# Decoder layer on eight cores: another order of the same steps on all five engines, and 8 instead of 21 filler turns on TensorE

### What does this kernel compute?

```python
def _L0_attn_ref(x, W_q, W_dkv, W_uk, W_uv, W_o, ln_gamma, ln_beta):
    q = heads(x @ W_q)
    lat = layernorm(x @ W_dkv) * ln_gamma + ln_beta
    k, v = heads(lat @ W_uk), heads(lat @ W_uv)
    q, k = apply_rope(q), apply_rope(k)
    return merge(softmax(causal(q @ k.T / sqrt(16))) @ v) @ W_o

def _L0_xattn_ref(query, key_in, value, w1, w2, w3, w4, b1, b2, b3, b4):
    q, k, v = heads(query @ w1.T + b1), heads(key_in @ w2.T + b2), heads(value @ w3.T + b3)
    return merge(softmax(q @ k.T / sqrt(16)) @ v) @ w4.T + b4

def _L0_ffn_ref(x, ...):
    shared = (silu(x @ shared_gate) * (x @ shared_up)) @ shared_down
    coef = top2(softmax(x @ router))                       # 8 experts
    routed = sum(coef[e] * ((silu(x @ gate[e]) * (x @ up[e])) @ down[e]) for e in range(8))
    return routed + shared

x = x + _L0_attn_ref(_layernorm(x), ...)                   # x: 128 sequences x 128 x 256
x = x + _L0_xattn_ref(_layernorm(x), ctx_1024, ctx_1024, ...)
x = x + _L0_ffn_ref(_layernorm(x), ...)
```

### Which lines change?

The strings of all five engines are replaced by others with the same number of each letter, except that TensorE's has 8 letters M where it had 21. No step, operand, buffer or wait is rewritten; the waits that depend on who used a bank before follow from the strings. Here are the first lines of the strings (block 0 and 1 for the most part); the rest of each is changed in the same manner, letter by letter, down to the last blocks.

```diff
     SYNC: (
-        "WIKWWUIWWIWWKKWIIIWWZWIXIUIIKKIXTFSSDIKIKCITSXSIDICFKKFITXSSKDCIIFIFTIXSSKDCFFKTXSISICKDFFSTKXDSCFFK"
-        "XDCFFGFG"),
+        "WIUWKWIWIWKKIWWIIWWKIWUXIIWIIXSTZSFDKCIIIKTSXIKKSDCFFSITKXISIDCFIFTKXSKSKIDCIFFITXSSICDFKFSKTXSCDFKF"
+        "XDCFFGFG"),
     POOL: (
-        "ZIKZIIIZZZZIIIKIZVUIVZIUVVUUIIIKXIIXIVUUVUVVUIIIIIIXIIIFKFFTITTTFFFIISFSSSFXIFFXFIITXFFFTTTFFFFFKSFS"
+        "ZZIIIKIZIIIKZZZZIUIVVUIVVZUUIIIXIVVIKUXUIUVVIUIIIIIXXIIIFFTFTITTFIFSSIFSSFFKIFFFXXITFFTIFFFTFTFFFSSI"
...
     SCALAR: (
-        "WWWIKZWWIWKIWIIWIWKWVUWVKUVIIUVUVIUWVIUKIXWWVIUXIVUVUVUWIVUAIVBIAUBBAIBTIBASTSBAIITXSAXSTKFFTFISFFKF"
+        "WWIWWKIWZIWWIIKKIWVUWIUVVKIVUWUVUIWVUIIKWVXUVIXUIVWVUUWVIBIUAIBAVUBAIBATBSIWABSTSIITXSATXKFFTFISFFFD"
...
     VECTOR: (
-        "IIWWWIIWWIIWIWKIIIWIWKIUVWVUIVKWIUVUIKIIVUVIUWIVUXIXVIXUIWVUXVIUVWUIIWABVIAVBIUAVIBUIBUIXAITBISIXTBS"
+        "IIWWIWIIWWIIIWIKIIWWKVUIVUIVWIVUIUKIIWVUWUVIKUVXIVUXIVWXIUVIUVXIUWIWBAIBIVAUIBAUVIBAVIUXIXBSITISBWTS"
...
     TENSOR: (
-        "MMMMMMMMIMIMIKMIMMMIMMMIKMMMIMIVUKVUVUIVVUUVKVIUUVUIVUVUVIUVIUIVIXVUVXUUIVVUUVVUUIVUAIBVUVAAUVBBIAAV"
+        "MMMIMMIIIMIKIMMKIIVUVUUVIVVUKVUVIVUUIUVUIVUVUKUVIVUIUVVXVUIVXUUVIVUVUIUABVBIBVUABAUIABUAVIABABVIUBAB"
...
-        "CDCDFCFFFCCDFCFFFFFGFGGGFFFFGFGGGGGFFFFFGFGGFFFGGGFGGGFFGGGGGFGFGGGFGGGFFGG"),
+        "CFFFFFGFFGGGFFFGFGGGGFFFFFGGGGFFFGGFGGFGGFFGGGFGGGFFGGGGGGFFGG"),
```

More of the change, by code:

```diff
@@ L233 @@
     SYNC: (
-        "WIKWWUIWWIWWKKWIIIWWZWIXIUIIKKIXTFSSDIKIKCITSXSIDICFKKFITXSSKDCIIFIFTIXSSKDCFFKTXSISICKDFFSTKXDSCFFK"
+        "WIUWKWIWIWKKIWWIIWWKIWUXIIWIIXSTZSFDKCIIIKTSXIKKSDCFFSITKXISIDCFIFTKXSKSKIDCIFFITXSSICDFKFSKTXSCDFKF"
         "XDCFFGFG"),
     POOL: (
-        "ZIKZIIIZZZZIIIKIZVUIVZIUVVUUIIIKXIIXIVUUVUVVUIIIIIIXIIIFKFFTITTTFFFIISFSSSFXIFFXFIITXFFFTTTFFFFFKSFS"
-        "SISIIFIFXFFIIFFFXFFFTTFTTFFFFFFSFSISSFIIKIXFIFIFFFFFFTTFFTTFFFFXFFFFSSSFSIIIFIXFFFXFFTFFKFFTTTFFFIFF"
-        "FFFSSSSFFXFXFFFKFFFTTTTFFFFFFFFFFSSSSFFXXFFFFFFFFFFFFFFFFFFFGFFFFGFFFGFGFFGGFGFFGGGGFGGGGFGFGFGG"),
+        "ZZIIIKIZIIIKZZZZIUIVVUIVVZUUIIIXIVVIKUXUIUVVIUIIIIIXXIIIFFTFTITTFIFSSIFSSFFKIFFFXXITFFTIFFFTFTFFFSSI"
@@ L240 @@
+        "SISFIIFXFFKFIFTFFFTXFIFTTFFFSFFFSFISSFIIFXIFIFFKFFFFIFTFFXFFTTFFTFSFFSSSFIIKIFIFXFFXFFFFFTFTFIFTTFFF"
+        "FFSFSSSFFXFFFXFFFKFTFFTFTTFFFFFSFSFSSFXFFFFFXFFFFFFFFFFFFFFFGFFFFGFFFGFFGGGFGFFGFGGGGFGGGFFGFGGG"),
     SCALAR: (
-        "WWWIKZWWIWKIWIIWIWKWVUWVKUVIIUVUVIUWVIUKIXWWVIUXIVUVUVUWIVUAIVBIAUBBAIBTIBASTSBAIITXSAXSTKFFTFISFFKF"
-        "DFTTFTTCFFITDSDFTDSFISDSTTSCTFFSCTCDCTIISCFFDXSTSXCTSFTFSFFTTKFFFKDICTSDSSDFSDDTSICFFTCIFFCDSTCFFTFS"
-        "IICFDFXTSFFSXFSTFCTSTFFKTFFFIFCTFFDSFSTSSDKIDSDCFCSIDFFCTCSFDCTFIFTFDTSFIFXTFFFSTXFTCFTSFFTFFSFFFTFK"
@@ L244 @@
-        "DCFSSISDTSDFDSCDDSCFFCTICFFISTTDFTFKFCSIITFSFXCFSFTXFTFFTSFTFFKFTFFFCTSFSDTSSTTSCFCTCSCFSFFFSTFCDFXD"
-        "FKDFFSDXFFSDTFTCDTFTSFFFFFTDFFFCKSDFTSSSDSCFDDCFFSCDCFFCFXFFCDXFFFFFFFFFFDFFCDDFFDDFCCDCCDFFCFCFFFFF"
-        "GGGFFGGFFGGGFFFGFGFFGGFGGGFGGGGGFFGGFG"),
-    VECTOR: (
-        "IIWWWIIWWIIWIWKIIIWIWKIUVWVUIVKWIUVUIKIIVUVIUWIVUXIXVIXUIWVUXVIUVWUIIWABVIAVBIUAVIBUIBUIXAITBISIXTBS"
[L249 to L253, removed]
@@ L254 @@
-    TENSOR: (
-        "MMMMMMMMIMIMIKMIMMMIMMMIKMMMIMIVUKVUVUIVVUUVKVIUUVUIVUVUVIUVIUIVIXVUVXUUIVVUUVVUUIVUAIBVUVAAUVBBIAAV"
[L256 to L261, removed]
-        "CDCDFCFFFCCDFCFFFFFGFGGGFFFFGFGGGGGFFFFFGFGGFFFGGGFGGGFFGGGGGFGFGGGFGGGFFGG"),
+        "WWIWWKIWZIWWIIKKIWVUWIUVVKIVUWUVUIWVUIIKWVXUVIXUIVWVUUWVIBIUAIBAVUBAIBATBSIWABSTSIITSXATXKFFTFISFFFD"
@@ new lines @@
+        "TFTTFCTSIFDTSFDSIDTSFFDTSKCTFCTDFITSCICSFTSFTSXCDTFFXTSTCFFKSFFTDFICDSDSFTSSDFFDSCTKCIFFTDSCIFCTSFCI"
+        "TIFDSXFTFSXTFCSFTFTSFKTFFFFFTCFSIFFDSTFSSDDKSCDFCIDSFCIFTDCFFTFSTTFFICISXSFTFDFTSFXCFTFTFKFTSFFFFCFK"
+        "FSTSDFSISTDCSFDDSCDTFICTFCSIFDFTCFTIFSFCIDFXTFFFXSFTFTSFTFTSFKFFTFCFDTFSTFSTSSTCSFCCTFSFFFTCSFDKCFDS"
+        "DFDSFXCDFFTFXFTSFDTFFTSFFTFFCSFDFSSFDSTDCSDKCFDFFDSCFCFCFXFCFXDFFFFFFFFFFDFFDFFDCDDFDCCCDCFCFFCFFFFG"
+        "FGGFFGGFFGFFGGFGGFGFFGFGGGFGGGFFGGFGGG"),
@@ new lines @@
+    VECTOR: (
+        "IIWWIWIIWWIIIWIKIIWWKVUIVUIVWIVUIUKIIWVUWUVIKUVXIVUXIVWXIUVIUVXIUWIWBAIBIVAUIBAUVIBAVIUXIXBSITISBWTS"
+        "ATXSAIBAXFTTFKISFKFFFDCDCDIDDCFICCFIIFTTTIFTITSITFSTSDTXSXSFXSCDFXSSICDFKDCDCDCFDCDKCTCIFFFIFTIFFFTS"
+        "TITSIDISFXTSXTTFXSFCSXCDFSSICFKCDFDCKDICFCCDFDTDIFTIFFIFITFSFSIFFSTXTITFXSFTDSTXCFDSFSXIFCSDFKDCCDFC"
+        "CFDCCDIDFKTIFFTFIFSTFISTIFFSTIXITFDCSTXFDTDFXSFXCSFSSCFDCDCDCFDDCCFTKTFTTFFTFTFSFFFSTSTKXFXSCFSXFDSF"
+        "CXDFSSCFDDCCDFCDCCFDDFTFFTFTKFSFFSFDSXKXCFXFCFDXFCDFCDDFDCDDFCFCCFFFDFDFFFCFCCDGFGGFGGGFFGFGGFFGGFGG"
+        "FGGFG"),
@@ new lines @@
+    TENSOR: (
+        "MMMIMMIIIMIKIMMKIIVUVUUVIVVUKVUVIVUUIUVUIVUVUKUVIVUIUVVXVUIVXUUVIVUVUIUABVBIBVUABAUIABUAVIABABVIUBAB"
+        "BISATBISITSAXTSABXATKFTKFFSFICDDFCDFFDCIDTFCFTFTFCTIFSDTSFDISTFDSTFFDTSITCDSTCFFFTSDIFCTSCFFTSCFDSTX"
+        "FTSFCXTDFFCTSFKFSCFDFDCDCTCDKTCDFIFTICDSDSFSDISFFFCDSTFCSTDCFSTDIFCFISFTCDSIFFTXCSFTFXFSFTCFKCSTFFTS"
+        "FFTFCDFDCKFDFFCTFCDFFCIDSTFFFDSTISFDSFIDCSTDFCDISFCSFFDSCTIFFFTFFTFSICDTFXSFFCTSXDFFTCFFSFDTFKTFFFTS"
+        "FFDCCFDCFFFCDKCFDFCFSTSDFISTFTSDICDSFTCSDFISDFFTCCSDIFTCIFTFDCISFTFFCDFFXFDTSFFFXFTFSFFTFFTCSTKDFSCD"
+        "FCFDCFDFCTFTDFFCTFSTSTFSFTSCSTFCSFCFSFKTFCSFTFFDSCFDFCDFDCSFXDFFDSFFTXFTFCFDSTFFFTDSCDFFDCFTCDFCFDFC"
+        "FSFFSDTKSTDSFFDCSDCTSFDFFFDSCKCDFSFCFCDFXFFCXFFFFFFDCFFFCFDFDFCDDFFFCDFFCFDFFFCDDDFDFCDCCDCFCFFFDCCF"
+        "CFFFFFGFFGGGFFFGFGGGGFFFFFGGGGFFFGGFGGFGGFFGGGFGGGFFGGGGGGFFGG"),
```

### Where does the old version spend its time?

The page is one execution under the profiler, slowest core; times in us unless marked ns, Lnnn a source line. Parts: engine busy times, 40 slices in busy tenths (PEclk is TensorE's granted clock), DMA queues, the critical chain, the costliest instruction groups (busy, mean ns, idle before and its releaser), DMA issues.

```text
span 470.1 us, 12746 instructions; the slowest of 8 cores (463.6 to 470.1 us)
## 1 busy us (share of the span) xinstructions
PE 415.2 (88%) x4902; PEld 347.1 (74%) x4902; DVE 354.7 (75%) x979; ACT 252.4 (54%) x569; POOL 230.7 (49%) x308
## 2 busy tenths in 40 slices
PE   6669878977999989999999989997899998879995
PEld 6558677755878867887788777885788777657884
DVE  3667899999678899888988898688667676576433
ACT  2535646663587367636854567546564642533432
POOL 3746656322665553656357524752364334412665
PEclk9788989999999999999999999999999999999999
DMA  7656235410521233121313005221510040002201
GB/s 195 168 146 188 69 98 128 139 46 26 178 80 35 64 95 117 32 81 55 114 64 92 26 2 126 63 65 47 148 36 4 25 134 25 3 24 91 90 3 46
DMA packets 43849, 37.20 MB, mean 79 GB/s; under 512 B 5644, under 2 KB 40844, under 8 KB 42764
## 3 DMA queue, kind: packets, MB, share of 16 engines
q1 hardware_dynamic: 43788, 36.38, 27.0%
HBM read 21.38 MB, written 2.16 MB: 50 GB/s over the span
## 4 chain that ended last, share of the span: by engine, by line
PE 39%; DVE 29%; POOL 9%; issue 8%; ACT 7%; DMA 3%; SPq 3%; POOLq 0%; DVEq 0%; ACTq 0%
PE gate_up_bank L1264 11%; PE down_bank L1264 7%; PE score_bank L1441 5%; PE setup_bank L1264 5%; DVE top_score L1163 4%; POOL hidden_c L814 3%; PE out_bank L1470 3%; DVE gated L1230 2%; POOL hidden_lo L819 2%; SPq L657 2%; ACT probs L936 2%; PE out_bank L1264 2%; DMA ctxT_in<-in_ctxT 2%; PE out_bank L1478 2%; DVE hidden L1240 1%
## 5 line engine op out<-in xcount | busy, mean ns | idle before, releaser
L819 POOL TENSOR_TENSOR hidden_lo<-hidden_c,hidden_hi 128x256 f16<-128x256 f32 x70 | 46.9, 671 | 69.7 <-ACT hidden_hi L971 69.6
L1163 DVE TENSOR_REDUCE top_score<-score_bank 128x4 f32<-128x512 f32 x102 | 68.6, 685 | 11.4 <-PE score_bank L1441 10.9
L1264 PE MATMUL gate_up_bank<-xT_hi_ffn,wide_hi 128*128 128x256 f16 x280 | 77.0, 275 | 0.0
L1264 PE MATMUL gate_up_bank<-xT_hi_ffn,wide_lo 128*128 128x256 f16 x280 | 76.8, 274 | 0.0
L1264 PE MATMUL gate_up_bank<-xT_lo_ffn,wide_hi 128*128 128x256 f16 x280 | 76.8, 274 | 0.0
L814 POOL TENSOR_TENSOR hidden_c<-hidden,coef_rows 128x256 f32<-128x256 f32 x56 | 40.7, 726 | 54.9 <-DVE hidden L1240 48.3
L936 ACT ACTIVATE probs<-score_bank 128x512 f32<-128x512 f32 x102 | 59.6, 598 | 14.5 <-PE score_bank L1441 14.0
L971 ACT CAST hidden_hi<-hidden_c 128x256 f16<-128x256 f32 x70 | 28.3, 404 | 55.4 <-POOL hidden_c L814 52.2
L1230 DVE SCALAR_TENSOR_TENSOR gated<-tanh_sb,gate_up_bank 128x256 f32<-128x256 f32 x70 | 29.2, 417 | 29.7 <-ACT tanh_sb L957 29.4
L786 POOL TENSOR_SCALAR_AFFINE_SELECT probs<-probs 128x512 f32<-128x512 f32 x64 | 40.3, 644 | 13.9 <-ACT probs L936 13.7
L957 ACT ACTIVATE tanh_sb<-gate_up_bank 128x256 f32<-128x256 f32 x70 | 26.8, 382 | 21.1 <-PE gate_up_bank L1264 20.2
(11 more groups left out here) (289 smaller groups left out, 1224.3 us busy)
## 6 DMA issues: line engine op xcount, KB each, us to landing
coef_rows<-coef_scratch_ffn SPq DMA_DIRECT2D x7, 1024.0 KB, 5.3
x_in<-in_x SPq DMA_DIRECT2D x8, 256.0 KB, 3.4
ctxT_in<-in_ctxT SPq DMA_DIRECT2D x16, 128.0 KB, 3.3
x_again<-in_x SPq DMA_DIRECT2D x8, 256.0 KB, 3.0
q_packed_selfo<-self_qk_hi SPq DMA_DIRECT2D x64, 32.0 KB
k_packed_selfo<-self_qk_hi SPq DMA_DIRECT2D x32, 64.0 KB, 2.4
k_packed_crosso<-cross_qk_hi SPq DMA_DIRECT2D x32, 64.0 KB, 3.1
q_packed_crosso<-cross_qk_hi SPq DMA_DIRECT2D x32, 64.0 KB, 2.4
```

Of the source, the lines that this page charges most:

```text
L819: nc.gpsimd.tensor_tensor(f.hidden_lo[:, n % 2, :], f.hidden_c[:, n % 2, :], f.hidden_hi[:, n % 2, :], ALU.subtract).then_inc(f.hidden_lo_ ...
L1163: nc.vector.reduce_max((top_prompt if b in PROMPT[z] else top_score)[s][:, heads:heads + HG], bank[:, :].rearrange("p (h k) -> p h k", h=H ...
L1264: last = mm(dst, a, b, start=(n == 1 and not opened), stop=(closes and n == 3 * len(pairs)), skip_group_check=True)
```

### How long did it take before?

| | before |
|---|---|
| time, median of 3 runs | 471.68 us (471.22 to 474.87) |
| span of the profiled execution, slowest core | 470.1 us |
| spans of the 8 cores | 463.6 to 470.1 us |
| TensorE matmul busy | 415.2 us, 88% |
| VectorE busy | 354.7 us, 75% |
| ScalarE busy | 252.4 us, 54% |
| GpSimd busy | 230.7 us, 49% |
| granted TensorE clock, mean of the slowest core | 0.977 |
| chain that ended last: PE, DVE, POOL, issue, ACT, DMA | 39%, 29%, 9%, 8%, 7%, 3% |

### What was predicted before the run?

The prediction took TensorE to bound the middle and block 0's way through the other engines and DMAs to pace the opening. It summed 471.7 - 2.3 (opening) - 1.4 (later idle time) = 468.0 us, range 460 to 477.

### Faster or slower?

New time over old: 1.0064, so slower.

| | before | after |
|---|---|---|
| time, median of 15 runs each, side by side | 473.47 us | 475.47 us |
| ratio after to before, 95% interval | | 1.0064 (1.0045 to 1.0083) |
| span of the profiled execution, slowest core | 470.1 us | 473.7 us |
| spans of the 8 cores | 463.6 to 470.1 us | 468.9 to 473.7 us |

Three of before's 15 runs and one of after's fell in a slower state with a lower clock and took 28 to 40 us longer; they count in the medians, but the ratio is of the other runs alone. The change made the kernel slower by 0.64%, some 3 us. The page after, slowest core: first the busy time, then busy shares and granted clock in 40 slices.

A forecast was written before the change was run, and what follows sets the result against it.

The forecast's parts named there:

- The 13 turns are worth 8.0 us of busy time and next to nothing in the end: TensorE's opening: 13 of 21 filler turns left out take 8.0 us of busy time, mostly filling gaps, counted as next to nothing.
- The new order brings the opening forward by 2.3 us, 0.8 us at the latent turn and 1.5 us at the rotary products: Block 0's opening: latent_turn and rotary 1 go ahead of the cross keys, bringing first scores 2.3 us earlier.
- TensorE bounds the middle: Outside the first 48 us: TensorE sets the pace, its matmuls leaving 42.2 us of 423 idle.
- 1.4 us of the later idle time are recovered: Behind the opening: the new strings recover 1.4 us, a thirtieth of 42.2 us idle, with uncertainty several times as large.
- The strongest way to the other side is the clock, 5 us in the opening, 477 us: Opening: fewer fillers leave another 10 us of work at half speed, costing about 5 us; slower by over 1%: chance 0.21.

### Why was the prediction wrong?

The forecast was 468.0 us, 0.8% faster than 471.7 us; the kernel became 0.64% slower (1.0045 to 1.0083), 475.5 us where the kernel before took 473.5 us in the same runs. That is inside the range of 460 to 477 us, but on the other side of no change.

The main cause of the measured outcome is the 13 filler turns left out, through TensorE's half clock. The new order with all 21 fillers took 1.0020 of before (0.9998 to 1.0041); the same order with 8 took 1.0064. The old order with 8 took 1.0125 (1.0104 to 1.0146). So the fillers are worth 0.4 points in the new order and 1.25 in the old one, and the new order by itself 0.2 points, which the interval does not tell from nothing. That is the time of the slowest core, which is the metric. The mean core tells it otherwise: over the runs that the ratios are formed of, its span was 467.6 us in the kernel before, 470.2 us in the new order with 21 fillers and 471.2 us with 8. The new order costs the average core more than the fillers do, but its cores lie closer together: the slowest was 1.6 us above the mean with 21 fillers, as against 3.4 us before.

**"The 13 turns are worth 8.0 us of busy time and next to nothing in the end": this step failed.** They were read as work that filled gaps, and the gaps were taken to be free. Filler work fell by 5.6 us only (13.0 to 7.4 us), since each one left ran longer, 410 instead of 314 ns, and the rest of TensorE's work took 3.4 us more, part of it at 1.2 GHz. The loss has two parts. In the opening the mean core was at the half clock for 23.2 of the first 48 us, by the pace of its matmuls, as against 15.9 us before and 12.5 us in the new order with the 13 turns put back. With them back, VectorE had done its first 30 us of work at 36.0 instead of 38.4 us and block 0's self-attention ended 1.9 us earlier on the mean core; 1.7 us of that lead was left at 101 us, although VectorE is full from 60 to 100 us (38.5 of 40 us). The other part comes at 113 to 121 us: TensorE idles in four gaps of 0.9 to 1.4 us around block 0's routing, and its clock falls to half on seven cores of eight, for 3 to 7 us. Seven filler turns in those gaps, with no other work added but one wait for their bank, kept the clock at 1.00 there on all cores and took the kernel from 1.0064 to 1.0019 (0.9994 to 1.0044). With the 13 turns put back and these seven as well it took 0.9989 (0.9972 to 1.0006), so these are two losses, which may overlap in part. In the old order the missing fillers cost more and elsewhere. There the mean core was at the half clock for 24.9 of the first 48 us, and yet block 0's self-attention ended 0.7 us earlier than before. Two cores of eight had 22 us of half clock behind 48 us and ended at 476.4 and 477.5 us, the others, with 5 to 11 us, between 467.1 and 471.9 us.

The Trainium skill, in "TensorE: Matmul & The Clock Gate", Part 1 on the clock gate, has a rule for this: "the default state is throttled, and activity releases the throttle". The traces here agree: TensorE starts at the half clock, and its matmuls of 256 columns start 0.21 us apart behind the gaps and 0.11 us apart later. The same section warns that with three or more cores of a die at work on dense matmuls the clock is to be budgeted at 1.95 GHz. That is not what this kernel shows: all eight cores work, TensorE is busy for 87% of the span, and at the upper level 256 columns start 0.11 us apart, which is 2.4 GHz. Here the measurement decides.

**"The new order brings the opening forward by 2.3 us, 0.8 us at the latent turn and 1.5 us at the rotary products": undersized, right in mechanism in part, and wrong in what it is worth.** The latent turn came 2.8 us earlier and the keys' rotary products 3.9 us, and block 0's self-attention ended at 55.3 instead of 58.5 us on the slowest cores. The turn had indeed been held on TensorE for 0.8 us: VectorE had its input ready at 19.5 us and it began at 20.3. The other 2.0 us came from a place that the sum doesn't name: VectorE took the latent's statistics at 13.8 instead of 16.7 us, since the new string puts them ahead of splitting weights. At the end of block 0's cross-attention 0.9 us was left (102.1 and 103.0 us), 0.3 us on the mean core. VectorE was nearly full in between, busy 50.2 of 52 us from 48 to 100 us. The prediction said that TensorE bounds the middle. By busy time this holds only from about 124 us on: the slowest core before had VectorE busy 22.0 and TensorE 19.2 of the 24 us up to there, then 36.2 and 43.1 of the next 46 us.

**"1.4 us of the later idle time are recovered": not so.** With the half clock of 113 us taken away by the seven filler turns, the changed kernel's mean core ended block 0's experts 0.5 us ahead of before (166.0 and 166.5 us), and its last block's 2.4 us behind (466.6 and 464.2 us). The new order therefore lost about 3 us in this stretch, and not by the clock: the mean core was at the half clock for 4.0 us behind 130 us, and for 4.3 us before. Which of its moves did it is open: two kernels that join one order up to 126 us to the other behind it took 1.0119 and 1.0188 of before and couldn't tell, since a joint makes new gaps and new stretches at half clock.

**"The strongest way to the other side is the clock, 5 us in the opening, 477 us": the right rival, with the place half wrong.** The half clock of the first 48 us did grow, by 7.3 us on the mean core. With the 13 turns back some 2 us were regained and not 5, part of it perhaps through a shorter half clock at 113 us, and filling the gaps there, where no filler had ever stood, regained as much. The loss stayed at 0.64%; with the same fillers left out of the old order it was 1.25%. Why the old order is the more sensitive one is not shown.

### What carries over to other kernels?

A filler on TensorE is not idle time in disguise: before one is removed, look at what the granted clock does behind every gap that remains, on all cores, and price the matmuls that follow at the lower level. Take the level in the first microseconds from the matmuls' own spacing, as the clock column of these traces reads 1.00 until its first recorded change. A lead won on one engine counts only if the engine that is full next gets its work earlier too; ask for that engine's busy time in the next stretch first. And an order is fitted as a whole: two halves of these orders joined took 1.2% and 1.9% more than the kernel before, more than either whole order.

### What did the runs show of the hardware that was not expected?

- The same program meets the half clock at different places on different cores. In the old order with 8 fillers the spans of one execution ran from 467.1 to 477.5 us, and the two longest cores had 22 us of half clock behind 48 us, the others 5 to 11 us. As the slowest core sets the time, such a spread is paid in full.
- No long wait stands ahead of the fall at 113 us: TensorE had worked in between, and its longest idle gap from 102 us on was 1.4 us. Still the clock fell on seven cores of eight, and with the gaps filled on none.
- How long TensorE stays at the half clock after the start differs from core to core and hangs on the work it is given: 5.0 to 8.2 us with 21 fillers in either order, 9.8 to 13.1 us with 8 in the new order, and 4.9 to 28.0 us with 8 in the old order, all in one execution each.
- Half clock in the opening can be free. In the old order with 8 fillers the mean core had 9 us more of it in the first 48 us than before (24.9 and 15.9 us), and block 0's self-attention ended at 57.6 us, with 58.3 us before.
